# Three edits of order at the seams of a five-stage transformer kernel: a copy on ScalarE, the waits of a normalisation, and loads that cross a stage's end

## The chip, the cores and the metric

The kernel runs on one core of a Trainium2 chip. The metric is the time of one execution on the device, in microseconds (us); the profile is of one such execution. TensorE (PE in the profile, with its weight loads as PEld) multiplies, VectorE (DVE) and ScalarE (ACT) work elementwise and can read its results in PSUM, GpSimd (POOL) works elementwise on SBUF, and SyncE (SP) issues nearly all DMAs. The engines run side by side and wait for each other through semaphores.

## The reference

Four sequences of 1024 rows of 512 numbers, 16 heads of 32:

```
x1 = layernorm(x  + mha(x,  x,   causal))     # stages proj1, self
x2 = layernorm(x1 + mha(x1, ctx))             # stages proj2, cross
z  = relu(x2 @ fc1.T + b1) * mask0
x3 = layernorm(x2 + (z @ fc2.T + b2) * mask0) # stage mlp
w  = softmax(x3 @ ctx.T)                      # stage last
out = x3 + w @ ctx
```

All in float32. Products are made of three matmuls over a high and a low part of each operand: "hi" is a rounded copy, "lo" the rest.

## The kernel before

The kernel is a row of stages, each a block of code for all five engines, and between two stages every engine waits for every other: SyncE waits for its own DMAs, all meet, SyncE clears the stage's semaphores one by one (`Space.clear`, line 100), all meet again. Within a stage each engine runs its instructions in the order in which the code lists them, so the order is written out by hand.

**Stage self** (`attend` with `causal`) handles 64 pairs of batch and head, "heads" below, in a pipeline. TensorE makes scores for the row maxima (`self_mx`, L661), VectorE reduces them (L951), TensorE turns the maxima (L708), VectorE splits them in two rows, high and low (`max_rows`, L961 and L963), SyncE copies these rows by DMA into the query stack (L583, L585), and TensorE makes the scores again with the maximum subtracted (`self_et`, L717), nine blocks a head, numbered k = 0 to 8. ScalarE exponentiates each block (`exps`, L832) and, ahead of block 5, copies the sums of values of the head before from PSUM (`copy_acc`, L838), once TensorE has finished them (L734). The banks of `self_et` are three and are taken in turn.

Beside the heads, the stage normalises the first batch of x1, eight tiles of 128 rows, a tile each five heads, in small steps that `beside(n, later)` spreads over the heads. In the last step, in heads 27, 32, ..., 62, TensorE turns the tile into one of the three banks (L701), ScalarE copies it as the high part (`first_srchi`, L855, in `norm_ops` at k = 5), and VectorE makes the low part (`first_srclo`, L986). VectorE's code has this step ahead of `max_rows` of the next head.

SyncE issues some fifteen DMAs a head: six of key and query rows, one of a length mask, one of values, five that store results, two of the maxima's rows, and in some heads one or two for the normalisation.

**Stage mlp** (`mlp`) works in eight units of 512 rows, (batch, half), four tiles each. Ahead of the first unit, VectorE inverts the denominators of all four batches (`reciprocals`, L1741) and masks them (L1745, one instruction a batch), scales the attention output of two tiles (L1752), and then for each tile takes the statistics and centres. GpSimd adds the residual (`sum2`, L1878), raises to the power -1/2 (L1871) and adds the norm's shift (L1888). GpSimd waits ahead of all this for `norm_in[0]` and `norm_in[1]`, the DMAs of gain and shift of the second and of the third norm. After the four tiles VectorE splits the first weight matrix (`split_w(0)`, L1839 and L1841). SyncE waits for that split, then loads the second matrix into the same buffer, and behind it the eight tiles of unit (0, 1) (L1693, L1694). TensorE's first product (`up_block`, L2019) stands behind a transposition of the first of these tiles (L1997).

At the end of the stage SyncE waits until the last results x3 are stored (L1735).

**Stage last** (`attend_context`): SyncE loads the first tile of x3 (L2127), the turned contexts of the batch (`raw_t`, L2117, two DMAs of 1 MB), the contexts (L2121, two of 1 MB) and more tiles. TensorE turns the tile (L2158); VectorE makes its low part (L2256) and then splits the turned contexts in high and low (`split_kt`, L2299 and L2301); TensorE's first scores (L2170) wait for that split.

Of the kernel before, what the change touches and what calls it, by code (L numbers as in the profile page):

```python
# [31 lines left out]
P = 128  # L32
B, S, D, H = 4, 1024, 512, 16
DK = D // H
NC = S // P
ND = D // P
# [14 lines left out]
def wait(eng, sem, value):  # L51

    if isinstance(value, int) and value <= 0:
        return
    eng.wait_ge(sem, value)
# [11 lines left out]
def f32(ap):  # L67
    return ap.bitcast(F32)
# [313 lines left out]
def attend(nc, stage, causal, ident, tri, scr, z_t, den, stored, norm=None):  # L382
# [53 lines left out]
    with ExitStack() as ctx:  # L436
# [387 lines left out]
        def _(act):  # L824
# [40 lines left out]
            for n in range(HEADS):  # L865
                for k in range(NE):
                    if k == half_end[0] and n:
                        copy_acc(n - 1)
                    if norm:
                        norm_ops(n, k)  # L870
                    exps(n, k)
# [71 lines left out]
        def _(dve):  # L943
# [90 lines left out]
            for n in range(HEADS):  # L1034
                for group in LATE:
                    reduce_tiles(n + 1, group)
                if norm:
                    norm_early(n)
                if n + 1 < HEADS:
                    max_rows(n + 1)  # L1040
                for group in EARLY:
                    reduce_tiles(n + 2, group)
                if norm:
                    norm_late(n)


# [31 lines left out]
def batches(eng, run):  # L1078

    for b in range(B):  # L1080
        run(b)
# [536 lines left out]

def mlp(nc, stage, ident, x1_rows, z_t, den, keep0, keep1, gains, w1, b1, w2, b2, x3_rows):


    with ExitStack() as ctx:
# [16 lines left out]
        y = [[s.sb(f"y{k}{i}", [P, D]) for i in range(R)] for k in range(2)]  # L1639
        x3 = [s.sb(f"x3{i}", [P, D]) for i in range(R)]  # L1640
        stats = [[s.sb(f"stats{k}{i}", [P, 6]) for i in range(R)] for k in range(2)]
# [27 lines left out]
        den_in, den_turned, rden_done, zn_done = (s.sem(n) for n in ("den_in", "den_turned", "rden_done", "zn_done"))  # L1669
        out = [s.sem(f"out{i}") for i in range(R)]  # L1670

# [17 lines left out]
        def _(sp):  # L1689
# [40 lines left out]
            sp.wait_ge(b2_split, 1)  # L1730
            sp.dma_start(f32(b2_rows[1:2, :]), f32(b2_lo[:, :])).then_inc(b2_in, 16)
            batches(sp, batch)
            store(B - 1, 1, R - 1)
            for i in range(R):
                sp.wait_ge(out[i], 16 * 2 * B)  # L1735

        @block.vector
        def _(dve):
            def reciprocals():
                dve.wait_ge(den_turned, 1)  # L1740
                dve.reciprocal(rden[:, :, :], up[0][:, :].rearrange("p (c h) -> p c h", c=NC)).then_inc(rden_done, 1)  # L1741
                dve.wait_ge(rden_done, 1)
                for b in range(B):
                    heads = rden[:, :, b * H:(b + 1) * H]
                    dve.tensor_tensor(heads, heads, keep1[:, NC * b:NC * (b + 1), :].broadcast_to([P, NC, H]), ALU.mult)\  # L1745
                       .then_inc(kept, 1)
# [96 lines left out]

            dve.wait_ge(norm_in[0], 32)
            reciprocals()
            dve.wait_ge(kept, B)
            for t in range(2):
                scale2(0, 0, t)
            for t in range(R):
                stats_of(0, 0, 0, t)  # L1850
                if t + 2 < R:
                    scale2(0, 0, t + 2)
                moments(0, 0, 0, t)
                centre(0, 0, 0, t)
            split_w(0)
            for t in range(R):
                turned_lo(0, 0, t)
# [10 lines left out]
        def _(pool):  # L1868
# [44 lines left out]
            pool.wait_ge(ready, 2)  # L1913
            for k in range(2):
                pool.wait_ge(norm_in[k], 32)
            sum2(0, 0, 0)
            for t in range(R):
# [3 lines left out]
                if t:  # L1921
                    add_shift(0, 0, 0, t - 1)
            add_shift(0, 0, 0, R - 1)
            batches(pool, batch)
            rstd(1, B - 1, 1, R - 1)
# [149 lines left out]

def attend_context(nc, stage, ident, x3_rows, ctx_rows, ctxt, out_rows):

    with ExitStack() as stack:
        s = Space(nc, stack, stage)
        R = 4  # L2080
        raw_t = [s.sb(f"raw_t{h}", [P, ND, HALF]) for h in range(NS)]
        raw = [s.sb(f"raw{h}", [P, NC // 2, D]) for h in range(2)]
# [15 lines left out]

        raw_t_in = [s.sem(f"raw_t_in{h}") for h in range(NS)]
        raw_in = [s.sem(f"raw_in{h}") for h in range(2)]  # L2100
# [12 lines left out]
        def _(sp):  # L2113
            def load_context(b):
                for h in range(NS):
                    wait(sp, kt_split, 2 * (b - 1) + h + 1)
                    sp.dma_start(raw_t[h][:, :, :], ctxt[b, :, h * HALF:(h + 1) * HALF].rearrange("(t p) s -> p t s", p=P))\  # L2117
                      .then_inc(raw_t_in[h], 16)
# [5 lines left out]
            def load(b, c):  # L2124
                n = NC * b + c
                wait(sp, o_done, n - R + 1)
                sp.dma_start(x3[c % R][:, :], x3_rows[b, c * P:(c + 1) * P, :]).then_inc(x3_in[c % R], 16)  # L2127
# [207 lines left out]
def build(nc, x, xt, ctx_rows, ctxt, wq1, wk1, wv1, wq2, wk2, wv2, g1, s1, g2, s2, g3, s3, w1, b1, w2, b2,  # L2335
# [11 lines left out]
    with ExitStack() as ctx:  # L2347
# [20 lines left out]
        attend(nc, "cross", False, ident_sb, tri, scr, z_t, den, values[1])  # L2368
        mlp(nc, "mlp", ident_sb, x1_rows, z_t, den, keep0, keep1, (g2, s2, g3, s3), w1, b1, w2, b2, x3_rows)
        attend_context(nc, "last", ident_sb, x3_rows, ctx_rows, ctxt, out)  # L2370

# [42 lines left out]
```

## Time and profile before

| what | us |
|---|---|
| three runs | 2901.99, 2903.47, 2911.85; median 2903.47 |
| the profiled execution | 2902.5, of which the profile's span is 2900.5 |
| TensorE busy (matmuls) | 2708.5, 93% of the span |
| VectorE, GpSimd, ScalarE busy | 1813.8, 1583.2, 1313.8 |
| stage self | about 307 to 914 |
| stage mlp | about 2164 to 2459 |
| stage last | about 2462 to 2900 |

The rows below are of the timeline (start, duration, engine, line, operation, what it writes and reads, and in brackets how long the engine had been idle and what ended that), of the answers on one line or tile (durations least, median and greatest in ns, first and last start), of the list of waits, and of the table by stretches.

### The profile page before, as it was taken

To read this page: it belongs to the slowest core of one execution; us is meant where nothing else is said; L and a number is where in the kernel's file an instruction comes from. 1 tells how busy PE (TensorE), PEld (TensorE's weight loads), DVE (VectorE), ACT (ScalarE), POOL (GpSimd) and SP (SyncE) were. 2 spreads that over 40 slices of the span, in tenths; PEclk is the share of its full clock that TensorE was granted. 3 is DMA by queue.
4 is the path that set the end of the run, shared out by engine and by line. 5 is a ranking of instruction groups with operands and counts; after the bars stand their busy time and mean duration, and the time that the engine had idled before them with its cause. 6 is when DMAs were issued, how large, how long until landed. Compare 5 with 4: busy or idle time off the path is not lost. (4 is left out here: it accounts for less than half of the span.)

```text
span 2900.5 us, 53550 instructions
## 1 busy us (share of the span) xinstructions
PE 2708.5 (93%) x20504; PEld 1976.4 (68%) x20504; DVE 1813.8 (63%) x3076; ACT 1313.8 (45%) x2505; POOL 1583.2 (55%) x1452
## 2 busy tenths in 40 slices
PE   7999899999998899979999999999976997899999
PEld 6888677777776688856565665656645675777877
DVE  6443578777774666356777767677637886444443
ACT  1212355666564344226666666666642333222222
POOL 0000488888885554228888888888875775000000
PEclk9999899999999999979999999999987999899999
DMA  6554354444444667423223223222313331412211
GB/s 247 210 214 162 104 153 140 129 138 129 134 129 131 232 245 259 154 56 115 75 75 87 77 75 83 81 75 79 85 54 116 108 99 55 146 56 86 95 37 37
DMA packets 209790, 345.18 MB, mean 119 GB/s; under 512 B 33233, under 2 KB 117841, under 8 KB 209538
## 3 DMA queue, kind: packets, MB, share of 16 engines
q1 hardware_dynamic: 209538, 341.78, 37.5%
q8 instruction: 164, 2.69, 0.4%
q14 instruction: 88, 0.72, 0.1%
HBM read 213.72 MB, written 126.88 MB: 117 GB/s over the span
## 5 line engine op out<-in xcount | busy, mean ns | idle before, releaser
L955 DVE TENSOR_REDUCE cross_shift<-cross_mx 128x1 f32<-128x1024 f32 x512 | 590.2, 1210 | 129.5 <-PE cross_mx L661 129.5
L832 ACT ACTIVATE cross_weights<-cross_et 128x512 f32<-128x512 f32 x1024 | 537.7, 601 | 205.3 <-PE cross_et L717 198.9
L897 POOL TENSOR_TENSOR cross_chain<-cross_chain,cross_weights 128x1024 f32<-128x1024 f32 x192 | 454.6, 2405 | 0.0
L951 DVE CUSTOM_DVE_ANT_0 self_mx<-self_mx,self_tri 128x128 f32<-128x128 f32 (+7 forms) x512 | 372.0, 780 | 52.1 <-PE self_mx L661 45.9
L897 POOL TENSOR_TENSOR cross_chain<-cross_weights 128x1024 f32<-128x1024 f32 x128 | 312.7, 2444 | 134.4 <-ACT cross_weights L832 134.4
L832 ACT ACTIVATE self_weights<-self_et 128x512 f32<-128x512 f32 x576 | 302.2, 605 | 183.4 <-PE self_et L717 182.9
L661 PE MATMUL cross_mx<-cross_k_stack,cross_q_stack 97*128 97x512 f32 x1024 | 366.6, 440 | 13.3 <-DMA cross_k_stack<-len_mask 11.7
L887 POOL TENSOR_TENSOR self_pair<-self_weights 128x896 f32<-128x896 f32 (+3 forms) x256 | 335.9, 1334 | 0.0
L717 PE MATMUL cross_et<-cross_q_stack,cross_k_stack 99*128 99x512 f32 x1024 | 331.8, 404 | 0.8 <-ACT cross_weights L832 0.6
L661 PEld LDWEIGHTS cross_mx<-cross_k_stack,cross_q_stack 97*128 97x128 f32 x1024 | 166.6, 192 | 122.2 <-DVE cross_shift L955 63.9
L734 PE MATMUL cross_acc<-cross_weights,cross_v 128*32 128x256 f32 x4096 | 247.5, 382 | 0.0
L717 PEld LDWEIGHTS cross_et<-cross_q_stack,cross_k_stack 99*128 99x128 f32 x1024 | 193.6, 189 | 78.2 <-ACT cross_weights L832 33.0
L661 PE MATMUL self_mx<-self_k_stack,self_q_stack 97*128 97x512 f32 (+3 forms) x768 | 220.8, 370 | 21.5 <-DVE self_shift L951 11.1
L717 PE MATMUL self_et<-self_q_stack,self_k_stack 99*128 99x512 f32 (+3 forms) x768 | 212.5, 367 | 14.6 <-DVE first_srclo L986 10.7
L880 POOL TENSOR_SCALAR_AFFINE_SELECT self_weights<-self_weights 128x128 f32<-128x128 f32 x512 | 137.6, 294 | 109.6 <-ACT self_weights L832 108.9
L734 PEld LDWEIGHTS cross_acc<-cross_weights,cross_v 128*32 128x32 f32 x4096 | 120.1, 109 | 111.8 <-issue 23.2
L661 PEld LDWEIGHTS self_mx<-self_k_stack,self_q_stack 97*128 97x128 f32 x768 | 132.3, 194 | 58.1 <-DVE self_shift L951 33.6
L919 POOL MEMSET self_k_stack<- 32x1024 f32 x4 | 3.6, 947 | 306.7 <-POOLq L96 306.7
L717 PEld LDWEIGHTS self_et<-self_q_stack,self_k_stack 99*128 99x128 f32 x768 | 132.3, 191 | 39.0 <-DVE first_srclo L986 12.4
L734 PE MATMUL self_acc<-self_weights,self_v 128*32 128x128 f32 (+1 forms) x3328 | 152.5, 319 | 0.0
L734 PEld LDWEIGHTS self_acc<-self_weights,self_v 128*32 128x32 f32 x3328 | 106.4, 110 | 49.1 <-issue 31.3
L1934 ACT ACTIVATE mlp_y<-mlp_y,mlp_rs 128x512 f32<-128x512 f32 x64 | 46.3, 724 | 128.1 <-POOL mlp_rs L1871 64.5
(272 smaller groups left out, 4845.6 us busy)
## 6 DMA issues: line engine op xcount, KB each, us to landing
self_k_stack<-k_split SPq DMA_DIRECT2D x192, 128.0 KB
self_q_stack<-q_split SPq DMA_DIRECT2D x192, 128.0 KB
cross_k_stack<-k_split SPq DMA_DIRECT2D x192, 128.0 KB
cross_q_stack<-q_split SPq DMA_DIRECT2D x192, 128.0 KB
proj_raw<-in_xt SPq DMA_DIRECT2D x16, 1024.0 KB, 8.2
v_heads<-all_v_batch SPq DMA_DIRECT2D x6, 2048.0 KB, 8.3
q_split<-proj_stage0hi SPq DMA_DIRECT2D x16, 512.0 KB, 2.6
q_split<-proj_stage0lo SPq DMA_DIRECT2D x16, 512.0 KB, 4.6
```

The costliest lines, as they stand in the source:

```text
L661: last = pe.matmul(scores(n, j, a, z), qst[n % RING][0:K_MAX, j * P:(j + 1) * P], kst[n % RING][0:K_MAX, a:z], start=True, stop=True)
L717: last = pe.matmul(bank_of(n, k)[:, at:at + z - a], kst[n % RING][0:K_EXP, i * P:(i + 1) * P], qst[n % RING][0:K_EXP, a:z], start=True, st ...
L734: last = pe.matmul(dst, lhs, blocks[:, ::j[1] - j[0], :], start=start, stop=False, tile_position=(0, r * DK), skip_group_check=True)
L832: act.activation(pt[n % 2][buffer][:, at:at + width], bank_of(n, k)[:, 0:width], ACT.Exp, scale=SCALE)\
L880: pool.affine_select(out=part, in_=part, pattern=[[1, P]], compare_op=ALU.is_ge, fill=0.0, base=0, channel_multiplier=-1).then_inc(cut_don ...
L887: pool.tensor_tensor(pair[n % 2][p][:, a:], weights(n, 2 * p, a, S), weights(n, 2 * p + 1, a, S), ALU.add).then_inc(sum_done, 1)
L897: pool.tensor_tensor(chain[n % 2][c][:, :], so_far[:, :], pt[n % 2][i][:, :], ALU.add).then_inc(sum_done, 1)
L919: pool.memset(f32(kst[i][3 * DK:P, :]), 1.0).then_inc(k_ones, 1)
L951: dve.tensor_tensor_reduce(out=scores(n, j, 0, end), in0=scores(n, j, 0, end), in1=tri_sb[:, S - end:S], scale=-1.0, scalar=3e38, op0=ALU.add,
L955: dve.tensor_reduce(out, scores(n, j, 0, S), AX.X, ALU.max, negate=True).then_inc(mx_read, 1)
L1934: act.activation(y[k][t][:, :], y[k][t][:, :], ACT.Copy, scale=rs[k][t][:, 1:2])\
```

## The change

The edits fall into three groups. In `attend`, `norm_ops(n, k)` stands ahead of `copy_acc(n - 1)`. In `mlp`, GpSimd awaits `norm_in[1]` after the first unit's norm, and the reciprocals of batch 0 alone are made at first, those of the three others behind the four tiles. Between `mlp` and `attend_context`, the tiles `x3`, their semaphores and the buffers of the turned contexts are allocated outside both stages: `mlp` loads the first turned contexts and no longer waits for its last stores, and `attend_context` waits for them ahead of its first load of the last batch.

```diff
@@ attend, ScalarE
             for n in range(HEADS):
                 for k in range(NE):
+                    if norm:
+                        norm_ops(n, k)
                     if k == half_end[0] and n:
                         copy_acc(n - 1)
-                    if norm:
-                        norm_ops(n, k)
                     exps(n, k)
@@ mlp
-        x3 = [s.sb(f"x3{i}", [P, D]) for i in range(R)]
+        x3 = across.rows
-        out = [s.sem(f"out{i}") for i in range(R)]
+        out = across.stored
@@ mlp, SyncE
             sp.dma_start(f32(b2_rows[1:2, :]), f32(b2_lo[:, :])).then_inc(b2_in, 16)
+            for h in range(NS):
+                sp.dma_start(across.context[h][:, :, :], ctxt[0, :, h * HALF:(h + 1) * HALF].rearrange("(t p) s -> p t s", p=P))\
+                  .then_inc(across.context_in[h], 16)
             batches(sp, batch)
             store(B - 1, 1, R - 1)
-            for i in range(R):
-                sp.wait_ge(out[i], 16 * 2 * B)
@@ mlp, VectorE
-            def reciprocals():
+            def reciprocals(first, end):
                 dve.wait_ge(den_turned, 1)
-                dve.reciprocal(rden[:, :, :], up[0][:, :].rearrange("p (c h) -> p c h", c=NC)).then_inc(rden_done, 1)
-                dve.wait_ge(rden_done, 1)
-                for b in range(B):
+                heads = slice(first * H, end * H)
+                dve.reciprocal(rden[:, :, heads], up[0][:, :].rearrange("p (c h) -> p c h", c=NC)[:, :, heads]).then_inc(rden_done, 1)
+                dve.wait_ge(rden_done, 2 if first else 1)
+                for b in range(first, end):
...
-            reciprocals()
-            dve.wait_ge(kept, B)
+            reciprocals(0, 1)
+            dve.wait_ge(kept, 1)
...
                 centre(0, 0, 0, t)
+            reciprocals(1, B)
             split_w(0)
+            dve.wait_ge(kept, B)
@@ mlp, GpSimd
-            for k in range(2):
-                pool.wait_ge(norm_in[k], 32)
+            pool.wait_ge(norm_in[0], 32)
             sum2(0, 0, 0)
...
             add_shift(0, 0, 0, R - 1)
+            pool.wait_ge(norm_in[1], 32)
             batches(pool, batch)
@@ attend_context
-        raw_t = [s.sb(f"raw_t{h}", [P, ND, HALF]) for h in range(NS)]
+        raw_t = across.context
-        raw_t_in = [s.sem(f"raw_t_in{h}") for h in range(NS)]
+        raw_t_in = across.context_in
+        s.sems.extend(across.context_in)
+        s.sems.extend(across.stored)
@@ attend_context, SyncE
-                for h in range(NS):
+                for h in range(NS if b else 0):
                     wait(sp, kt_split, 2 * (b - 1) + h + 1)
...
+                if b == B - 1 and c == 0:
+                    for stored in across.stored:
+                        sp.wait_ge(stored, 16 * 2 * B)
```

ScalarE in one of the eight heads of stage self that turn a tile. `self_acc_sb` is the copy of the sums of values, `first_srchi` the high part of the turned tile, the five and four `self_weights` are the exponentials of a head. Before:

```order
L832 ACTIVATE self_weights_1<-self_et 128x512 x5
L838 ACTIVATE self_acc_sb<-self_acc 128x512
L855 ACTIVATE first_srchi<-self_et 128x4x128
L832 ACTIVATE self_weights_1<-self_et 128x512 x4
L832 ACTIVATE self_weights_0<-self_et 128x512 x2
```

After:

```order
L832 ACTIVATE self_weights_1<-self_et 128x512 x5
L855 ACTIVATE first_srchi<-self_et 128x4x128
L838 ACTIVATE self_acc_sb<-self_acc 128x512
L832 ACTIVATE self_weights_1<-self_et 128x512 x4
L832 ACTIVATE self_weights_0<-self_et 128x512 x2
```

The two have changed places, and nothing else on this engine has.

VectorE at the start of stage mlp. `mlp_rden` are the reciprocals, `mlp_zn` the scaled attention output, `mlp_w_hi` and `mlp_w_lo` the parts of the first weight matrix. Before, the start and the place of the split:

```order
L1741 RECIPROCAL mlp_rden<-mlp_up 128x512
L1745 TENSOR_TENSOR mlp_rden<-mlp_rden,all_keep 128x8x16 x4
L1752 TENSOR_TENSOR mlp_zn<-mlp_z_rows,mlp_rden 128x512 x2
...
L1777 SCALAR_TENSOR_TENSOR mlp_y<-mlp_y,mlp_mv,mlp_gain 128x512
L1839 CAST mlp_w_hi<-mlp_w_raw 128x2048
L1841 TENSOR_TENSOR mlp_w_lo<-mlp_w_raw,mlp_w_hi 128x2048
```

After:

```order
L1753 RECIPROCAL mlp_rden<-mlp_up 128x8x16
L1757 TENSOR_TENSOR mlp_rden<-mlp_rden,all_keep 128x8x16
L1764 TENSOR_TENSOR mlp_zn<-mlp_z_rows,mlp_rden 128x512 x2
...
L1789 SCALAR_TENSOR_TENSOR mlp_y<-mlp_y,mlp_mv,mlp_gain 128x512
L1753 RECIPROCAL mlp_rden<-mlp_up 128x8x48
L1757 TENSOR_TENSOR mlp_rden<-mlp_rden,all_keep 128x8x16 x3
L1851 CAST mlp_w_hi<-mlp_w_raw 128x2048
L1853 TENSOR_TENSOR mlp_w_lo<-mlp_w_raw,mlp_w_hi 128x2048
```

A quarter of the reciprocals stays at the head; three quarters stand between the last centring and the split of the weights.

SyncE where stage mlp ends and stage last begins. The ISA rows are the clears of semaphores. Before:

```order
L100 ISA x48
L96 UNCONDITIONAL_BRANCH
L2112 UNCONDITIONAL_BRANCH
L2127 DMA last_x<-x_rows 128x512
L2117 DMA last_raw_t<-in_ctxt 128x4x512 x2
L2121 DMA last_raw<-in_ctx 128x4x512 x2
L2127 DMA last_x<-x_rows 128x512 x3
```

After:

```order
L100 ISA x44
L96 UNCONDITIONAL_BRANCH
L2128 UNCONDITIONAL_BRANCH
L2146 DMA last_x<-x_rows 128x512
L2137 DMA last_raw<-in_ctx 128x4x512 x2
L2146 DMA last_x<-x_rows 128x512 x3
```

The two loads of turned contexts have left this place (they stand in stage mlp behind `mlp_b_rows`), and four semaphores fewer are cleared here; four more are cleared at the kernel's end.

## Rows read from the trace of the kernel before

**Rows 1.** Timeline of head 47, which turns a tile: start, us, engine, line, operation.
```profile
757.37 2.56 ACT L832 ACTIVATE self_weights<-self_et 128x512 f32<-128x512 f32 x5 [2.15 <-PE self_et L717]
...
759.09 0.63 PE L701 MATMUL self_et<-all_ident,self_x 128*128 128x128 f32 x4
...
761.33 0.27 PE L708 MATMUL self_et<-all_ident,self_shift 128*8 128x128 f32 x1
...
761.52 0.60 ACT L838 ACTIVATE self_acc_sb<-self_acc 128x512 f32<-128x512 f32 x1 [1.59 <-PE self_acc L734]
...
762.02 0.59 ACT L855 ACTIVATE first_srchi<-self_et 128x512 fp32r<-128x512 f32 x1
...
763.25 0.27 DVE L961 CAST self_row_hi<-self_et 8x128 fp32r<-8x128 f32 x1
```
**Rows 2.** Timeline of head 48, which turns none, and the start of head 49.
```profile
767.88 1.09 ACT L832 ACTIVATE self_weights<-self_et 128x512 f32<-128x512 f32 x2 [2.23 <-PE self_et L717]
...
771.57 0.28 DVE L961 CAST self_row_hi<-self_et 8x128 fp32r<-8x128 f32 x1 [1.12 <-PE self_et L708]
...
776.28 1.09 ACT L832 ACTIVATE self_weights<-self_et 128x512 f32<-128x512 f32 x2 [2.17 <-PE self_et L717]
```
**Rows 3.** Line L855, who waited for it: us in all, times.
```profile
DVE first_srclo L986: 21.8, 8
```
**Rows 4.** Timeline of the start of stage mlp.
```profile
2173.99 3.36 DVE L1741 RECIPROCAL mlp_rden<-mlp_up 128x512 f32<-128x512 f32 x1 [7.21 <-DMA mlp_shift<-in_s]
...
2177.38 0.90 DVE L1745 TENSOR_TENSOR mlp_rden<-mlp_rden,all_keep 128x128 f32<-128x128 f32 x4
...
2182.89 2.48 POOL L1878 TENSOR_TENSOR mlp_y<-mlp_zn,mlp_x 128x512 f32<-128x512 f32 x2 [23.87 <-DMA mlp_shift<-in_s]
...
2194.57 5.16 POOL L1888 TENSOR_TENSOR mlp_x<-mlp_y,mlp_shift 128x512 f32<-128x512 f32 x2
...
2205.99 1.11 PE L1997 MATMUL mlp_z_rows<-all_ident,mlp_z 128*128 128x128 f32 x4 [4.71 <-DMA mlp_z<-z_t]
```
**Rows 5.** Waits of SyncE from 2455 to 2462: us in all, times, longest.
```profile
SPq L1735 <- DMA x_rows<-mlp_x: 1.6, 2, 1.2
```
**Rows 6.** Line L100 between the two stages: the clears of semaphores.
```profile
L100 SPq EVENT_SEMAPHORE_RANGE_CLEAR  x48: 25/28/30, 2458.8 to 2461.5; - x48
```
**Rows 7.** Timeline of the start of stage last.
```profile
2461.81 0.32 SPq L2127 DMA_DIRECT2D last_x<-x_rows  x1
...
2467.79 1.23 DVE L2299 CAST last_kthi<-last_raw_t 128x2048 fp32r<-128x2048 f32 x1 [0.80 <-DMA last_raw_t<-in_ctxt]
```
**Rows 8.** The tile `self_rden`: a reciprocal of a quarter of that size.
```profile
L968 DVE RECIPROCAL self_rden<-self_et x1: 958/958/958, 500.3 to 500.3; 128x128 f32<-128x128 f32 x1
```
**Rows 9.** The tile `mlp_w_lo`: the second half of both splits of weights.
```profile
L1841 DVE TENSOR_TENSOR mlp_w_lo<-mlp_w_raw,mlp_w_hi x2: 2294/2764/3235, 2195.4 to 2205.7; 128x2048 fp32r<-128x2048 f32 x2
```
**Rows 10.** DMA issues from 2450 to 2500: count, KB each, us to landing.
```profile
last_raw_t<-in_ctxt SPq DMA_DIRECT2D x3, 1024.0 KB, 5.8
```
**Rows 11.** Line L1997 from 2225 to 2245: the transpositions for unit (1, 0).
```profile
L1997 PE MATMUL mlp_z_rows<-all_ident,mlp_z x12: 270/272/329, 2237.1 to 2243.9; 128*128 128x128 f32 x12
```
**Rows 12.** Stretches: length, busy us of PE, PEld, DVE, ACT, POOL, then granted clock, DMA share, GB/s.
```profile
728.00:738.00 10.00, 9.94 (x109) 7.75 (x110) 5.46 (x16) 5.83 (x12) 7.64 (x12) 0.83 0.49 141
2471.40:2476.90 5.50, 5.41 (x13) 4.28 (x14) 3.37 (x2) 0.00 (x0) 0.00 (x0) 0.50 1.04 380
```
**Rows 13.** Timeline of SyncE's queue in heads 42, 43 and 47.
```profile
716.63 2.75 SPq L570 DMA_DIRECT2D self_q_stack<-q_split  x3
...
723.68 0.66 SPq L583 DMA_DIRECT2D self_q_stack<-self_row_hi  x1
...
759.76 0.54 SPq L592 DMA_DIRECT2D den<-self_acc_sb  x1
763.54 0.66 SPq L583 DMA_DIRECT2D self_q_stack<-self_row_hi  x1
```
**Rows 14.** Timeline of TensorE at the start of head 44.
```profile
728.07 0.73 PE L717 MATMUL self_et<-self_q_stack,self_k_stack 99*128 99x512 f32 x2 [1.79 <-DMA self_q_stack<-self_row_lo]
```

More of the change, by code:

```diff
@@ L1044, in _ @@
                     norm_late(n)
+@dataclass
+class Across:
+    rows: list
+    stored: list
+    context: list
+    context_in: list
 @dataclass
@@ L1616, in _, with mlp @@
                     step(b, j)
-def mlp(nc, stage, ident, x1_rows, z_t, den, keep0, keep1, gains, w1, b1, w2, b2, x3_rows):
+def mlp(nc, stage, ident, x1_rows, z_t, den, keep0, keep1, gains, w1, b1, w2, b2, x3_rows, ctxt, across):
     with ExitStack() as ctx:
@@ L2073, in _, with attend_context @@
             batches(pe, batch)
-def attend_context(nc, stage, ident, x3_rows, ctx_rows, ctxt, out_rows):
+def attend_context(nc, stage, ident, x3_rows, ctx_rows, ctxt, out_rows, across):
     with ExitStack() as stack:
@@ L2368, in build @@
         attend(nc, "cross", False, ident_sb, tri, scr, z_t, den, values[1])
-        mlp(nc, "mlp", ident_sb, x1_rows, z_t, den, keep0, keep1, (g2, s2, g3, s3), w1, b1, w2, b2, x3_rows)
-        attend_context(nc, "last", ident_sb, x3_rows, ctx_rows, ctxt, out)
+        across = Across([s.sb(f"x3{i}", [P, D]) for i in range(4)], [s.sem(f"x3_out{i}") for i in range(4)],
+                        [s.sb(f"context{h}", [P, ND, HALF]) for h in range(NS)], [s.sem(f"context_in{h}") for h in range(NS)])
+        mlp(nc, "mlp", ident_sb, x1_rows, z_t, den, keep0, keep1, (g2, s2, g3, s3), w1, b1, w2, b2, x3_rows, ctxt, across)
+        attend_context(nc, "last", ident_sb, x3_rows, ctx_rows, ctxt, out, across)
 def layout(inputs):
```

## The prediction, made before the changed kernel ran

> **What bounds the kernel now.** I read the page's busy table first: TensorE is busy most of the span, so only time in which TensorE stands or runs at half clock can be won. The chain of waits on the page reaches back no further than the start of the last stage, so for the earlier stages I read the timeline at each place that the diff touches and ask there which wait ends last.
>
> In stage self a head that turns a tile lasts 767.88 - 757.37 = 10.51 us, the plain head behind it 776.28 - 767.88 = 8.40 [rows 1, 2]. The difference, 2.11 us, is in one interval. In the plain head VectorE splits the row of maxima 771.57 - 767.88 = 3.69 us after the first exponential; in the other 763.25 - 757.37 = 5.88 us after. From there to the next head's first exponential it is 4.63 and 4.71 us, the same. So VectorE's arrival at this row sets the head's length, and in the turning head it is late because its code wants the low part of the tile first, which wants ScalarE's high part, which stands behind the copy of the sums of values, which waits for TensorE. Over the eight such heads VectorE waited 21.8 us for that high part, 2.7 each [rows 3].
>
> At the start of stage mlp TensorE waits for a long chain that goes through GpSimd, VectorE's split of the weights and the loads that SyncE issues behind it; its last link is the 4.71 us wait for a DMA at 2205.99 [rows 4]. At the start of stage last it is SyncE's wait for the stores, the clears, a load, and VectorE's split of the contexts [rows 5 to 7].
>
> **The change, part by part. ScalarE's high part first.** The tile is turned at 759.09 + 0.63 = 759.72 and the five exponentials end at 757.37 + 2.56 = 759.93 [rows 1]. Now the high part can run at once, to about 760.6, in the 1.59 us in which ScalarE waited for TensorE anyway. The copy still starts at 761.52, so ScalarE loses nothing; block 5 comes half a microsecond sooner. VectorE's low part filled the 0.64 us from 762.02 + 0.59 = 762.61 to 763.25; it now ends at about 761.3, before TensorE has turned the maxima, at 761.33 + 0.27 = 761.60. The row can go no sooner than that; by the plain head it goes 3.69 + 0.63 (TensorE's work on the tile) after the first exponential, at 761.69. I take 761.64 between the two. The gain is 763.25 - 761.64 = 1.61 us. Seven heads give 11.3. In the eighth, head 62, there are no more maxima to make and the next head waits for the row's DMA, so I take a little less, 1.4. **Sum 12.7 us.** The bounds: nothing, if the next head is held by something else; 2.11 x 8 = 16.9 if TensorE's tile work vanished in its idle time too. I stay near the upper row because the interval behind the row has the same length in both kinds of head. What is moved past: only the copy, whose readers (SyncE's stores, TensorE's next values) come microseconds later.
>
> **The wait for the second norm's rows and the reciprocals.** VectorE's first work stays at 2173.99, when the first norm's rows have landed [rows 4]. A reciprocal of a quarter of the elements took 0.96 us [rows 8] in place of 3.36, and one masking in place of four is 0.90 / 4 = 0.2. The scaled output is then ready at about 2175.9, 3.1 us sooner. GpSimd no longer stands until 2182.89 [rows 4]; it starts at about 2176.0. The second tile's z bounds the next step, and I take 6.6 us for the norm's chain as a whole (6.9 less some 0.3 for tiles that land only then; it could be 1 us less, since tiles 2 and 3 were asked for last and their landing is not in the rows). Then the moved part comes back on VectorE, ahead of the split: 3.36 x 3/4 = 2.5 and three maskings 0.7, 3.2 us. That leaves 3.4. The split's second half took 3.235 us here and 2.294 the other time [rows 9]; the slow one overlapped two additions of GpSimd that took 5.16 together, against 2.48 for two at 2182.89 [rows 4]. GpSimd is now done with them before the split, as the 3.2 us of moved work stand between, so I add 0.9 and drop 0.4 for the start of the moved work, which the additions now meet. **3.9 us**, between 2.5 (late tiles, a slow split still) and 4.5. The split releases the load of the second weights and the tiles behind it, whose landing ends TensorE's wait at 2205.99, so this comes off the path in full. The weights' own landing does not bind: the third norm's rows, asked for behind them, were there before 2182.89.
>
> The Trainium skill, "SBUF — State Buffer", section "SBUF: two separate sides", says that VectorE and GpSimd share a port pair as an exclusive lock, taken for a whole instruction, by VectorE also where it has two SBUF inputs. By that rule the slow split is the loser of such a race, and if GpSimd's additions were still to meet it, the part would be worth 3.0 us, not 3.9.
>
> **Contexts loaded in stage mlp, no wait for the stores.** SyncE waited 1.6 us for its stores [rows 5]. Four clears fewer at (2461.5 - 2458.8) / 47 = 0.057 each are 0.2 [rows 6], and these come back at the kernel's end. VectorE stood 0.80 us for the turned contexts after the tile's low part was made [rows 7]; they now lie in SBUF. So TensorE's first scores come 1.6 + 0.2 + 0.8 = 2.6 sooner, and 0.2 is paid back: **2.4 us**. What is late next is VectorE's own split. The upper bound is the same, as the first x3 tile must land in any case; the lower is 1.4, if the load of x3 meets the last stores.
>
> The two loads of 1 MB now stand in SyncE's queue ahead of the tiles of unit (1, 0), at about 5.8 us [rows 10]. Those tiles were asked for from 2211.1, and TensorE turned the first at 2237.1 [rows 11], more than 20 us later. I cost them at nothing; without that cover they would cost 5.8. SyncE's new wait in stage last is for stores long landed.
>
> **The sum.** 12.7 + 3.9 + 2.4 = 19.0 us off the profiled execution's 2902.5: 2883.5. The median of the runs is 1.0 above that execution, so I predict **2884.5 us**, 0.65% less.
>
> **Clock.** After its long idling at the start of stage last TensorE does 5.5 us of dense work at the lower level, 1.2 GHz (granted 0.50) [rows 12]. Such restarts now fall at other times. A microsecond more or less at that level is worth 0.5, and I allow 2 us either way for all of them, an estimate: four microseconds of the kind in that row.
>
> **Rivals.** (a) SyncE's queue takes over in stage self. In head 47 SyncE stood from 760.30 to 763.54, 3.2 us, but behind head 42 three issues took 2.75, 0.92 each where single ones take 0.54 and 0.66, and the row of head 43 was issued only at 723.68 [rows 13]; TensorE then stood 1.79 us for it [rows 14] and ran the next 10 us at a mean granted clock of 0.83 [rows 12], which is 0.17 x 10 = 1.7 us of work lost. The change takes 1.6 us of SyncE's slack out of each turning head. For it: SyncE issues as much in plain heads, which are shorter. Against it: 3.2 us in head 47 is twice what goes. If half of the gain in self is lost so, 6.3 us, the time is 2890.8. (b) The opposite: the stall of head 43 depends on when issues are slow, and at other times it may be absorbed; then 1.79 + 1.7 = 3.5 us more go, 2881.0. (c) The high part first does nothing, since the head is held elsewhere, by GpSimd's sums or the DMA of the row: only 6.3 us remain, 2897.2. Against it speak the equal intervals behind the row. (d) Slower: mechanism (a) in its worst form. The stall of head 43 cost the same 3.5 us. If each turning head sets one off behind it, 8 x 3.5 = 28 us come on top, and 2884.5 becomes 2912.5. It decides from six such stalls on (6 x 3.5 = 21 > 19.0); I found one in this trace, behind a turning head. (e) The context loads do delay unit (1, 0): at most 5.8 us, 2890.3.
>
> **How the numbers follow.** Forecast, 2880 to 2888: 0.68. Rivals (a) and (e), around 2890.5: 0.16. (b), around 2881 and below: 0.08. (c), around 2897: 0.06. (d): 0.02. A measurement of this kernel tells some 0.3% from no change, here 8.7 us, so the line lies at 2894.8: faster 0.92, same 0.06, slower 0.02. The range that leaves out two in ten at most goes from 2879 to 2892, with the clock's 2 us and the bounds 2.5 to 4.5 and 1.4 to 2.4 in it.
>
> **What would show it.** In the new profile the turning heads should last 8.9 us, with VectorE's row 4.3 us after the first exponential and no wait of TensorE for the low part. GpSimd's first addition in stage mlp should start some 7 us sooner against VectorE's reciprocal, and TensorE's first product of the stage 3.9 us sooner. In stage last no wait for stores and contexts should be left, and the first scores should follow the end of stage mlp's arithmetic 2.6 us closer. The prediction is wrong if turning heads stay above 10 us, if SyncE's queue issues the rows late in many heads, or if the tiles of unit (1, 0) become a wait of TensorE.

## The result and the profile after

| | before | after |
|---|---|---|
| median of the runs, us | 2903.7 (2901.99 to 2911.85) | 2877.5 (2874.16 to 2881.33) |
| profiled execution, span / own time, us | 2900.5 / 2902.5 | 2877.0 / 2878.95 |
| predicted | | 2884.5, range 2879 to 2892 |

The ratio is 0.9905, with a 95% interval of 0.9882 to 0.9928: 26.2 us less between the medians, 23.5 us between the profiled executions. The direction came out as forecast; the time lies 7.0 us under the forecast and 1.5 us under the range. Two later jobs ran the changed kernel again beside the one before and gave ratios of 0.9919 and 0.9921. The three ratios stand for gains of 23 to 28 us.

**Stage self.** The timeline of the same head as in [rows 1], number 47, after the change (start, us, engine, line, operation, and the idle time before it):

```profile
748.13 2.56 ACT L832 ACTIVATE self_weights<-self_et 128x512 f32<-128x512 f32 x5 [2.17 <-PE self_et L717]
750.53 0.65 ACT L855 ACTIVATE first_srchi<-self_et 128x512 fp32r<-128x512 f32 x1
752.28 0.60 ACT L838 ACTIVATE self_acc_sb<-self_acc 128x512 f32<-128x512 f32 x1 [1.10 <-PE self_acc L734]
...
749.85 0.63 PE L701 MATMUL self_et<-all_ident,self_x 128*128 128x128 f32 x4
...
752.09 0.27 PE L708 MATMUL self_et<-all_ident,self_shift 128*8 128x128 f32 x1
...
751.21 0.69 DVE L986 TENSOR_TENSOR first_srclo<-self_et,first_srchi 128x512 fp32r<-128x512 f32 x1 [0.52 <-ACT first_srchi L855]
752.40 0.28 DVE L961 CAST self_row_hi<-self_et 8x128 fp32r<-8x128 f32 x1 [0.50 <-PE self_et L708]
...
757.12 0.60 ACT L832 ACTIVATE self_weights<-self_et 128x512 f32<-128x512 f32 x1 [2.18 <-PE self_et L717]
```

The high part runs right behind the exponentials, in the time in which ScalarE had waited. The low part is done at 751.21 + 0.69 = 751.90, and VectorE's row goes 752.40 - 748.13 = 4.27 us after the first exponential, once TensorE has turned the maxima; before it was 5.88 [rows 1]. The head lasts 757.12 - 748.13 = 8.99 us in place of 10.51. Line L855 now keeps VectorE only this long (us in all, times), against 21.8 [rows 3]:

```profile
ACT first_srchi L855: 4.2, 8
```

In the kernel before, TensorE's waits from 330 to 900 us had this for the low part (us in total, times, longest):

```profile
PE self_et L717 <- DVE first_srclo L986: 9.2, 7, 1.3
```

In the list of the changed kernel from 330 to 880 us there is none for the low part; the longest sum there, and a smaller one, are:

```profile
PE self_mx L661 <- DVE self_shift L951: 7.7, 13, 1.1
...
PE self_et L717 <- DMA self_q_stack<-self_row_lo: 0.8, 2, 0.5
```

**Start of stage mlp**, the timeline that answers to [rows 4]:

```profile
2157.92 0.96 DVE L1753 RECIPROCAL mlp_rden<-mlp_up 128x128 f32<-128x128 f32 x1 [7.71 <-DMA mlp_shift<-in_s]
...
2171.59 2.55 DVE L1753 RECIPROCAL mlp_rden<-mlp_up 128x384 f32<-128x384 f32 x1
2174.18 0.91 DVE L1757 TENSOR_TENSOR mlp_rden<-mlp_rden,all_keep 128x128 f32<-128x128 f32 x3
...
2176.25 2.29 DVE L1853 TENSOR_TENSOR mlp_w_lo<-mlp_w_raw,mlp_w_hi 128x2048 fp32r<-128x2048 f32 x1
...
2160.11 2.67 POOL L1892 TENSOR_TENSOR mlp_y<-mlp_zn,mlp_x 128x512 f32<-128x512 f32 x2 [17.66 <-DVE mlp_zn L1764]
...
2172.05 2.48 POOL L1902 TENSOR_TENSOR mlp_x<-mlp_y,mlp_shift 128x512 f32<-128x512 f32 x2
...
2185.73 1.12 PE L2011 MATMUL mlp_z_rows<-all_ident,mlp_z 128*128 128x128 f32 x4 [4.50 <-DMA mlp_z<-z_t]
```

Counted from VectorE's reciprocal, GpSimd starts after 2160.11 - 2157.92 = 2.19 us in place of 8.90, 6.7 sooner. The moved part takes 3.5 us ahead of the split of the weights; the split is 2.29 us, not 3.235, since GpSimd's last additions (2.48, not 5.16) are over by 2174.53. The tiles for TensorE are there 27.81 us after the reciprocal in place of 32.00 [rows 4]: 4.2 us sooner.

**Into stage last**, the timeline that answers to [rows 7]:

```profile
2438.86 0.32 SPq L2146 DMA_DIRECT2D last_x<-x_rows  x1
...
2444.05 1.22 DVE L2318 CAST last_kthi<-all_context 128x2048 fp32r<-128x2048 f32 x1
```

VectorE no longer waits for a load here: 5.19 us from SyncE's load to this row, before 5.98. From the end of GpSimd's last addition of stage mlp to that load it is 3.50 us in place of 5.47, so 2.76 less together, of which some 0.2 come back at the kernel's end, an estimate from four clears at 0.057 us each [rows 6]. In stage mlp TensorE turned the tiles of unit (1, 0) at 2217.0, 31.3 us behind the first tile's transposition at 2185.73; in the kernel before it was 2237.1 - 2205.99 = 31.1 us [rows 4, 11]. The two loads of 1 MB, which SyncE now issues ahead of them, made no difference that can be seen here.

### The profile page after: what moved, and what is told of

Its sections match the earlier page's. It is cut to its first block and busy times, and to the rows that moved or that the text cites. A ratio compares the mean times of both kernels' runs of the same rounds, so it can differ in the third digit from the quotient of the medians.

```text
span 2877.0 us, 53552 instructions
## 1 busy us (share of the span) xinstructions
PE 2702.9 (94%) x20504; PEld 1972.1 (69%) x20504; DVE 1814.3 (63%) x3077; ACT 1310.3 (46%) x2505; POOL 1581.4 (55%) x1452
```

## The experiments

**1. ScalarE's order alone.** The first hunk of the diff and nothing else, on the kernel before.

```diff
                 for k in range(NE):
+                    if norm:
+                        norm_ops(n, k)
                     if k == half_end[0] and n:
                         copy_acc(n - 1)
-                    if norm:
-                        norm_ops(n, k)
```

> Only ScalarE's order in stage self is changed, the rest is the kernel before. Theory 1 (each part is worth its own term, and what came on top in the changed kernel is the scatter of SyncE's slow issues between executions): each of the eight turning heads lasts about 1.55 us less, 12.4 us in all, 2891 against 2903.5 in the median; in single executions up to 5 us more or less by stalls like that of head 43. Theory 2 (the earlier high part also takes the stalls away for good): 16 us or more, about 2887, and no turning head is followed by a stall.

Measured: 2883.2 us against 2902.0, ratio 0.9939 (0.9925 to 0.9953): 17.7 us less by the ratio, with an interval from 13.6 to 21.8, and 18.9 between the medians. The eight turning heads gave 12.4 us in the profile, close to the term of 12.7, but the edit gave some 5 to 6 us more. The size is theory 2's. The stall of head 43 was gone in this profile, but so it was in those of experiments 2 and 3, which left the order on ScalarE alone, so it is not the reason.

**2. The start of stage mlp alone**, both of its hunks.

> Only the start of stage mlp is changed: the second norm's rows awaited later and the reciprocals of batch 0 first. Theory 1: TensorE's first product of the stage comes 4.2 us sooner, 2899.3 in the median, and stages before and behind keep their lengths but for stalls and the clock. Theory 2: nothing different here.

Measured: 2901.2 us, ratio 0.9996 (0.9983 to 1.0009). From the reciprocal to the first product of the stage it is 28.68 us in place of 32.77, a gain of 4.1; the medians don't show it, for the executions of this kernel lie between 2893.97 and 2908.47. Its profile shows why. Four of its seven turning heads between 27 and 57 last 12.1 us and not 10.5. Stretches (length, busy us of PE, PEld, DVE, ACT, POOL, granted clock, DMA share, GB/s), one around such a head and one around a turning head of 10.5:

```profile
569.00:581.00 12.00, 10.69 (x114) 7.76 (x114) 7.00 (x19) 5.81 (x11) 9.55 (x17) 0.86 0.45 123
...
712.00:724.00 12.00, 10.69 (x143) 8.29 (x136) 7.99 (x23) 5.82 (x11) 9.54 (x18) 1.00 0.41 120
```

and TensorE in the first one:

```profile
575.86 0.50 PE L717 MATMUL self_et<-self_q_stack,self_k_stack 99*128 99x512 f32 x1 [1.31 <-DVE first_srclo L986]
...
577.81 2.36 PE L734 MATMUL self_acc<-self_weights,self_v 128*32 128x256 f32 x26
```

TensorE waits 1.31 us for the low part, as in the seven heads from 27 to 57 of all five profiles with the old order of ScalarE. From 1.6 us behind the end of that wait the granted clock is 0.50, 1.2 GHz, for 3.4 us, and 26 products that take 1.29 us in the stretch from 712 take 2.36. The head loses 1.6 us. The profile of the kernel before happened to have no such head. This was the first sight of what the prediction lacked.

**3. The seam into stage last alone.**

> Only the loads and stores across the last seam are changed. Theory 1: the first scores of stage last come 2.8 us sooner and the end pays 0.2 back, 2.6 us, 2900.9 in the median. If other places of SBUF for the two context buffers mattered, stages self to cross would change their lengths too; theory 1 expects them as before, within 1 us apart from stalls.

Measured: 2902.2 us, ratio 0.9996 (0.9983 to 1.001). From GpSimd's end to the first scores 12.31 us in place of 15.15: the term is there (2.8 us), under a scatter of 14 us from one execution to another.

**4. The two edits of the mlp start apart**, a profile of each. First only GpSimd's wait:

```diff
-            for k in range(2):
-                pool.wait_ge(norm_in[k], 32)
+            pool.wait_ge(norm_in[0], 32)
...
             add_shift(0, 0, 0, R - 1)
+            pool.wait_ge(norm_in[1], 32)
```

> The kernel before with one edit, GpSimd's wait for the second norm's rows put behind the first norm. Theory 1 (GpSimd's start is the chain's head; by VectorE's scaled output it can start 3.9 us sooner, at 178.96 less 173.99 = 5.0 us after VectorE's reciprocal starts): the first addition 3.9 us sooner against the reciprocal's start and the stage's first product 3.9 us sooner, so this edit alone gives nearly all of the term and splitting the reciprocals gives nothing more. Theory 2 (both are needed): under 2 us.

and only the reciprocals in two parts:

> The kernel before with one edit, the reciprocals of the later batches put behind the first norm. Theory 1: GpSimd still waits for the second norm's rows, so its first addition stands where it did, and the 3.2 us moved behind the norm come on the path ahead of the split of the weights; with a split that is 0.9 faster the first product comes about 2.3 us later than before. Theory 2 (VectorE has slack there): the first product does not move.

Measured: with the wait alone the first product comes 28.94 us after the reciprocal, 3.8 sooner than before; with the reciprocals alone 35.05, 2.3 later; with both 28.68. So theory 1 held for both, but for 0.3 to 0.4 us: the wait is the term, and splitting the reciprocals adds only that much to it and loses without it. The prediction had added the two up as one chain and did not price them apart. The rows of the split and of GpSimd's last additions with the wait alone:

```profile
2195.81 3.24 DVE L1841 TENSOR_TENSOR mlp_w_lo<-mlp_w_raw,mlp_w_hi 128x2048 fp32r<-128x2048 f32 x1
...
2195.02 5.16 POOL L1888 TENSOR_TENSOR mlp_x<-mlp_y,mlp_shift 128x512 f32<-128x512 f32 x2
```

and with the reciprocals in two parts:

```profile
2204.56 2.29 DVE L1842 TENSOR_TENSOR mlp_w_lo<-mlp_w_raw,mlp_w_hi 128x2048 fp32r<-128x2048 f32 x1
...
2200.36 2.48 POOL L1891 TENSOR_TENSOR mlp_x<-mlp_y,mlp_shift 128x512 f32<-128x512 f32 x2
```

Where the two overlap, both are slow; where the moved reciprocals stand between them, both are fast. The Trainium skill, "SBUF — State Buffer", section "SBUF: two separate sides", says that VectorE, in an operation with two SBUF inputs, and GpSimd share a port pair that the one which starts first holds for its whole instruction. The traces agree: beside each other the split takes 0.95 us longer and the two additions 2.7 longer.

**5. SyncE's row ahead of its stores**, on the changed kernel. The edit reaches both attention stages; the rows below are of stage self.

```diff
                 if n + 2 < HEADS:
                     load(n + 2)
+                if n + 1 < HEADS:
+                    max_rows(n + 1)
                 if n >= 2:
                     store(n - 2)
...
-                if n + 1 < HEADS:
-                    max_rows(n + 1)
```

> The changed kernel, and in both attention stages SyncE issues the two DMAs of the maxima's rows ahead of the stores of results and the normalisation's loads, not behind them. Theory 1: the plain heads whose rows are issued over 1 us late (heads 4, 5, 6, 24, 34, 49, 59 to 61 in the changed kernel's trace, 0.4 to 1.3 us each, some 6 us together) last 8.4 us, so 2871.5 against 2877.5, and executions scatter less. Theory 2: no gain, since SyncE's issues are as many as before and only their order differs.

Measured: 2979.7 us, ratio 1.0267 (1.0232 to 1.0303), some 100 us slower than the changed kernel. Both theories missed. SyncE's queue and its wait in stage self:

```profile
412.44 0.34 SPq L573 DMA_DIRECT2D self_v<-v_heads  x1
419.44 0.66 SPq L583 DMA_DIRECT2D self_q_stack<-self_row_hi  x1
420.14 0.64 SPq L585 DMA_DIRECT2D self_q_stack<-self_row_lo  x1
420.82 1.83 SPq L591 DMA_DIRECT2D z_t<-self_acc_sb  x4
422.69 0.55 SPq L592 DMA_DIRECT2D den<-self_acc_sb  x1
423.28 1.36 SPq L568 DMA_DIRECT2D self_k_stack<-k_split  x3
```

```profile
SPq L583 <- DVE self_row_hi L961: 163.3, 58, 7.0
```

and what TensorE waited for:

```profile
PE self_mx L661 <- DMA self_k_stack<-len_mask: 52.6, 33, 4.1
```

The queue now stands up to 7 us at the row, and the stores and the next head's loads stand behind it; TensorE then waits for these loads, every other head. A head's fifteen issues take 7.3 us here (3.5 for the loads, 3.8 for the row and the stores), with heads of 8.4, so this queue has little time to wait while work that could go stands behind it.

**6. Fewer issues.** The changed kernel with a head's four stores as one (the semaphore counts follow, not shown):

```diff
-                for r in range(HPG):
-                    sp.dma_start(rows[r, :, :], acc_sb[n % 2][r * DK:(r + 1) * DK, 0:2 * P]).then_inc(z_out[n % 2], 16)
+                sp.dma_start(rows, acc_sb[n % 2][:, 0:2 * P]).then_inc(z_out[n % 2], 16)
```

> The changed kernel, with a head's four stores of sums (one for each 32 partitions) issued as one; 12 issues of SyncE for a head in place of 15. Theory 1 (what is left of longer heads in stage self, 9.0 us in place of 8.4 in four or five plain heads, comes from rows that SyncE issues late, as it has some 8 us of issues in 8.4 us): about 2 to 5 us less than the changed kernel, no late rows, and in stage cross nothing. Theory 2 (late rows come from elsewhere): no difference, or a loss if one transfer of 128 rows takes longer to issue than four of 32.

> The kernel g_one_store once more. Theory 1 (late rows are SyncE's, and one issue for four stores takes them away): 2 to 4 us less than the changed kernel of this job. Theory 2: the same within 1 us.

Measured: 0.9911 (0.9893 to 0.993) and 0.9914 (0.9895 to 0.9932) of the kernel before. In the same two jobs ran the changed kernel:

> The changed kernel itself once more, with another profile. Theory 1 (the change gains its own terms, 19.2 us, and beside them takes away stalls and clock falls of stage self, whose number differs from execution to execution): again some 26 us below the kernel before, 2875 to 2879, with turning heads of 9.0 us and no low stretch of the clock in any of them. Theory 2 (the 7 us beyond the sum were luck of four executions): the ratio moves to that of the sum, 0.9935, some 2883.

> The changed kernel a third time. Theory 1 (own terms 19.2 us and about 5 us of clock falls and stalls that go): 22 to 27 us less than the kernel before. Theory 2 (own terms alone): 19 us less, ratio 0.9935.

Measured: 0.9919 (0.9898 to 0.9939) and 0.9921 (0.9904 to 0.9939), 23.5 and 22.9 us less. The first lies between its two theories, the second in the range of theory 1; each interval still reaches the 0.9935 of the prediction's own terms alone. In the first job heads 4 to 10 all last 8.4 us with one store, in the second two of them 8.8 and 9.0; in the changed kernel two to five of them lie above 8.5 in each of three profiles. SyncE now stands idle ahead of the row, 2.9 us here where head 47 of the changed kernel leaves 1.7:

```profile
746.98 0.53 SPq L591 DMA_DIRECT2D den<-self_acc_sb  x1
750.41 0.67 SPq L583 DMA_DIRECT2D self_q_stack<-self_row_hi  x1
```

By the ratios one store is some 2 us faster than the changed kernel, both times, but the intervals are some 5 us wide each way, so a gain is not shown. Then the loads too, six as four (these lines stand in place of the two loops over `k_rows` and `q_rows`):

```diff
+                sp.dma_start(f32(kst[u][0:DK, :]), k_rows[0][n, :, :]).then_inc(qk_in[u], 16)
+                sp.dma_start(f32(kst[u][DK:3 * DK, :]), k_split[:, heads, :]).then_inc(qk_in[u], 16)
+                sp.dma_start(f32(qst[u][0:2 * DK, :]), q_split[:, heads, :]).then_inc(qk_in[u], 16)
+                sp.dma_start(f32(qst[u][2 * DK:3 * DK, :]), q_rows[0][n, :, :]).then_inc(qk_in[u], 16)
```

> The changed kernel with a head's four stores of sums issued as one and its six loads of scores' operands as four: 10 issues of SyncE for a head in place of 15. Theory 1 (late rows and the long heads 3 to 11 are SyncE's): as the kernel with one store, 4 to 6 us less than the changed kernel in the profile, plain heads all 8.4 us, another microsecond at most. Theory 2 (nothing more to gain, fewer but larger transfers land later): equal to the changed kernel or slower.

Measured: 3368.2 us, ratio 1.1602 (1.1577 to 1.1627): theory 2's direction, and a size that neither had. Landing (count, KB each, median us from issue) of the values, 2.4 us in the changed kernel, and SyncE's queue:

```profile
self_v<-v_heads SPq DMA_DIRECT2D x4, 128.0 KB, 12.8
```

```profile
717.82 0.59 SPq L591 DMA_DIRECT2D z_t<-self_acc_sb  x1
718.45 3.59 SPq L592 DMA_DIRECT2D den<-self_acc_sb  x1
```

SyncE's queue from 700 to 748 us (packets, MB, share of 16 engines), in this kernel and in the changed one:

```profile
q1 hardware_dynamic: 2311, 4.31, 26.8%
```

```profile
q1 hardware_dynamic: 4367, 6.61, 48.4%
```

The mean share of the 16 engines is nearly halved, but so are the bytes that were moved, so these two rows alone do not tell how the work is spread. A stretch in which TensorE stands and waits for a load tells more (length, busy us of PE, granted clock, DMA share, GB/s):

```profile
724.00:725.00 1.00, 0.00 (x0) 1.00 0.14 57
```

From 723 to 726 us the share is 0.13 to 0.15 at 49 to 57 GB/s, where two of 16 engines would be 0.125: the work seems to lie on few of them. The Trainium skill, "DMA: Bandwidth & Descriptors", section "Why a DMA increments its semaphore by 16 and not by 1", says that a transfer runs on the largest number of engines up to 16 that divides the slowest dimension of both sides; the source of the two merged loads has 2 there. The low share agrees. That this is the cause of the 16% is argued and not shown, as no run varied that dimension alone.

**7. Does TensorE's stand make the clock fall?** Three pairs. In each the second kernel differs only in matrix products of no use that fill the wait (scores of maxima made twice more in a bank that is made again later). Pair one: in the changed kernel, TensorE waits in every head between blocks 5 and 6 until VectorE has read two maxima.

```diff
                 exp_block(n, 5)
+                for _ in range(2):
+                    fill(n + 2, EARLY[1])
+                if n + 2 < HEADS:
+                    pe.wait_ge(mx_read, number[n + 2, EARLY[0][-1]] + 1)
                 exp_block(n, 6)
```

(the two lines with `fill` only in the second kernel)

> The changed kernel with a wait added on TensorE in every head of stage self, between blocks 5 and 6: it waits until VectorE has read the first two tiles of maxima that TensorE has just made. TensorE stands there about a microsecond in each head. Theory 1 (a stand of this kind in a dense loop lets the clock fall now and then, which costs 1.6 us each time; in the order before, 4, 5 and 6 of eight turning heads lasted 12.1 us in place of 10.5 in three profiles): beside the wait itself, low stretches of the clock of 3.4 us in some ten to thirty heads, and 15 to 50 us more than the next kernel. Theory 2 (the clock falls for another reason): the same time as the next kernel within 0.3%.

> The kernel h_idle with matrix products of no use ahead of the added wait: the scores of the next group of maxima, made twice more, about a microsecond of work, so that TensorE waits as long but hardly stands. Theory 1: no head with a low stretch of the clock, and 15 to 50 us less than h_idle. Theory 2: the time of h_idle, or more if the products outlast the wait.

Measured: 2942.8 and 2941.9 us. Theory 1 missed: TensorE stood 0.86 us in 62 heads, and no head behind the first had a low stretch:

```profile
PE self_et L717 <- DVE self_shift L953: 53.0, 62, 0.9
```

Pair two makes the stand as long as in the old order: VectorE fills 128 x 512 elements of a spare buffer behind these two maxima, and TensorE waits for that.

> The kernel h_idle with VectorE filling 128 x 512 elements of a buffer of no use (0.49 us) after the first two maxima of each head of stage self, and TensorE waiting for that: it stands some 1.4 us in 62 heads, as long as in the turning heads of the order before (1.31), where h_idle stood 0.86 and no head showed a fall of the clock. Theory 1 (a stand of this length makes the clock fall in a good part of the cases, 15 of 35 there, at 1.6 us each): beside 0.5 us a head more than h_idle (2975) low stretches of 3.4 us in 15 to 35 heads, 24 to 55 us on top, 2995 to 3030, and that much more than m_long_filled. Theory 2 (the length of the stand is not what makes it fall): heads of 10.0 us throughout, 2970 to 2980, the same as m_long_filled.

> The kernel l_idle_long with about a microsecond of matrix products of no use ahead of the wait, so that TensorE stands some 0.4 us. Both theories: heads of 10.0 us, no low stretches in stage self behind its start, 2970 to 2980. If low stretches are found here too, the stand is not their cause.

Measured: 2985.5 us with the stand and 2974.9 with the wait filled, 1.0276 (1.0252 to 1.03) and 1.0246 (1.0224 to 1.0267) of the kernel before. The waits of the two, from 330 to 950 us:

```profile
PE self_et L719 <- DVE self_pause L1048: 80.0, 58, 1.4
```

```profile
PE self_et L726 <- DVE self_pause L1057: 32.9, 58, 0.6
```

With the stand of 1.4 us ten low stretches of 3.4 us lie in the 62 heads with a stand. Beside the same heads with the wait filled, six of these ten last 1.5 to 1.6 us longer (11.6 for 10.0, 12.1 for 10.6) and four only 0.8 to 0.9 (11.6 for 10.7). A stretch around one of the four, head 21:

```profile
545.50:557.50 12.00, 10.62 (x113) 8.03 (x112) 9.65 (x25) 5.79 (x12) 7.90 (x14) 0.86 0.37 99
```

With the wait filled there is none. The difference between the medians was 10.6 us, with no execution of the one kernel below one of the other, and 12.9 in the ten heads of the profiles. That is less than the 24 expected, as one stand in six was followed by a fall and not three in seven, and four falls cost half as much. The direction is theory 1's, and theory 2 fell. Pair three is the kernel before and the same kernel with the fill in its turning heads. Head 62 has no maxima left to make again, so the fill does nothing there and seven heads are filled:

> The kernel before with nothing of the change, but in the eight turning heads of stage self the same products of no use (about a microsecond) between blocks 5 and 6, in TensorE's wait of 1.31 us for the low part. Theory 1: each turning head lasts 10.5 us as in the profile of the kernel before, none 12.1, no low stretch of the clock in them; in the median some 5 us less than the kernel before (3 falls of 1.6 us), ratio 0.998. Theory 2 (the clock's falls do not come from this wait): some turning heads still last 12.1 us, ratio 1.000 or above.

Measured: 2899.5 against 2903.1, ratio 0.9989 (0.9979 to 0.9999): 3.6 us less, where theory 1 had some 5 and theory 2 none, with an interval from 0.3 to 6.1. All turning heads from 27 to 57 last 10.5 us in its profile. Head 62, the one that was not filled, lasts 11.1 us where it lasts 9.5 in the five profiles with the old order and no fill, and it holds the only low stretch of heads 2 to 62 in this profile:

```profile
897.55 1.44 PE L724 MATMUL self_et<-self_q_stack,self_k_stack 99*128 99x512 f32 x4 [1.54 <-DVE first_srclo L996]
898.92 2.36 PE L741 MATMUL self_acc<-self_weights,self_v 128*32 128x256 f32 x26
```

## Why the prediction came out short

**Its own terms, one by one.** ScalarE's high part: forecast 12.7 us, measured 12.4 (on average 10.53 less 8.97 for seven heads, and 1.5 for head 62), with VectorE's row at the very time that was worked out. The mlp start: 3.9, measured 4.2; the later start of the split, its faster time and the tiles that don't bind were as written, but the price belongs to the wait alone. The seam: 2.4, measured 2.5 net. The context loads cost nothing, as forecast. The sum is 19.1 us of 19.0; misses of 0.1 to 0.3 in the terms cancel in it. Rivals (a), (c), (d) and (e) did not happen.

**The step that failed is what the sum was set against.** The prediction took one profiled execution, carried its distance of 1.0 us to the median along, and gave the clock 2 us either way, sized by restarts in stage last. Its clock term looked for restarts that move and not for falls that a wait in the dense loop sets off. In five profiles with the old order of ScalarE the number of turning heads of 12.1 us among the seven was 0, 0, 4, 5 and 6, in all 15 of 35; in six profiles with the new order it was none of 42. Three of seven at 1.6 us are 4.8 us that a usual execution of the kernel before paid and the profiled one did not. They go with the wait. The forecast had the wait's own 1.6 us right and did not see the second price behind it. Experiment 1 is the clearest count: 12.4 + 4.8 = 17.2, measured 17.7, with 12.4 alone outside its interval. Experiment 7 bears the cause out: with the stand filled the falls are gone, and the head that stayed unfilled has one. The size is less sure. Pair three found 3.6 us for the seven heads, and the gains of experiments 1 to 3 by their ratios, 17.7 + 1.2 + 1.2, add up to 20, less than the 23 to 28 of the whole; their intervals of some 4 us each way allow both.

The granted clock that stands beside each time says the same for executions without a trace. Of the 60 timed executions of the kernel before that ran beside the experiments, ten had a mean of 0.965 and took 2907.0 us on average, four had 0.970 and took 2895.6. Seven falls of 3.4 us at half clock lower a mean over 2900 us by 0.004 and cost 11.2 us, close to those 11.4; it is no proof that all of it lies in turning heads.

**Rival (b) came true in every profile but that of before.** Heads 43 and 44 together took 20.4 us in the profiled execution of before [rows 12, 14] and 16.8 to 18.4 in the eleven others read for it, with the old order of ScalarE or the new. The full stall was a chance of that one execution, where the prediction had taken it as the kernel's habit and the case without it as unlikely, at 0.08. In the difference of the profiled executions (23.5 us) it stands for 3.6, beside 12.4 + 4.2 + 2.5; the 0.8 left over were not traced. Between the medians it stands for little, and the falls of the clock stand for 4.8, so that 19.1 + 4.8 = some 24 us are accounted for, against 26.2 measured first and 23.5 and 22.9 by the two later ratios. The other 2 us of the first are within its interval.

**The range** (2879 to 2892) had no place for a gain that the traced execution could not show. It would have had one, had the scatter of the three times before, 10 us, been asked what makes it. As ratios to the 2903.47 of before the range went from 0.9916 to 0.9960; the two later ratios lie just inside it, so falling outside by 1.5 us was in part chance, and the missing term was not.

## What to carry to other kernels

A wait of TensorE that is taken out of a dense loop can be worth more than its length, by the falls of the clock that it sets off now and then; these may be absent from the one execution that was traced, so look at the granted clock beside every timed run and not only at the one with the trace. Before an issue is moved on an in-order queue, add up what stands behind it: here a row issued ahead of five stores cost some 100 us. Fewer issues are no gain in themselves: four stores as one changed the time by no more than the noise, and six loads as four made it 16% longer, probably because the merged loads ran on few DMA engines.

## What the runs showed of the hardware

- Stands of TensorE of 0.86 us, in each of 62 heads, made the clock fall nowhere; stands of 1.31 to 1.4 us did so 15 times in 35 and 10 times in 62, each time to 1.2 GHz for 3.4 us. It cost 1.5 to 1.6 us of time in 21 of these heads and 0.8 to 0.9 in four. Why some stands do it and others don't was not settled.
- Executions of the kernel before on one chip differ by up to 18 us (2891.74 to 2909.31), and their mean granted clock goes from 0.970 to 0.964.
- A store's issue that takes 0.54 us in the changed kernel took 3.6 to 4.8 us in the kernel with merged loads and stores: there SyncE's own queue is held up behind slow transfers.
- A split on VectorE and two additions on GpSimd took 3.24 and 5.16 us together, 2.29 and 2.48 apart.
